# Relative attention: position scores over near keys only, the far keys' constant folded into two key arrays

**Trace summary.** One profiled execution on the slowest core, in us unless ns is written; L12 is line 12 of the kernel. 1 busy time (PEld: TensorE's weight loads), 2 busy tenths in 40 slices (PEclk: granted clock), 3 DMA queues, 4 the chain that ended last, 5 costly groups with the idle time before them and its releaser, 6 DMA issues. The chain is left out here.

```text
span 2016.9 us, 59178 instructions
## 1 busy us (share of the span) xinstructions
PE 1735.5 (86%) x21927; PEld 1431.5 (71%) x21927; DVE 1401.1 (69%) x3278; ACT 942.8 (47%) x2369; POOL 907.4 (45%) x1742
## 2 busy tenths in 40 slices
PE   5999999999979864996999999999999998566650
PEld 4888888888857754995788888778888887344330
DVE  6777777777768764766978878778878886523233
ACT  2121211121167642774677777677767775122220
POOL 3333333333114564664333545555555555555661
PEclk9999999999989976997999999999999999776775
DMA  8900000000040002223233333333333334163427
GB/s 303 138 0 0 0 0 0 0 0 0 1 177 12 22 33 59 70 72 125 54 70 65 77 73 75 72 75 82 75 74 78 74 78 104 51 173 112 125 75 260
DMA packets 312956, 147.80 MB, mean 73 GB/s; under 512 B 205143, under 2 KB 291573, under 8 KB 312309
## 3 DMA queue, kind: packets, MB, share of 16 engines
q1 hardware_dynamic: 300164, 118.58, 25.3%
q0 software_dynamic: 12544, 25.91, 3.9%
HBM read 72.23 MB, written 73.37 MB: 72 GB/s over the span
## 5 line engine op out<-in xcount | busy, mean ns | idle before, releaser
L2188 POOL DMA_INDIRECT x_slots<-rel_x,rel_at x128 | 126.6, 989 | 231.9 <-PE rel_s_ps L1735 208.3
L2336 DVE TENSOR_REDUCE rel_neg_max<-rel_s_ps 128x4 f32<-128x1020 f32 x128 | 156.1, 1220 | 95.8 <-PE rel_s_ps L1735 94.9
L535 PE MATMUL tok_main_ps<-tok_w_h,tok_feat_h 128*128 128x512 f32 x512 | 205.5, 401 | 0.5 <-DVE tok_feat_low L99 0.5
L1995 ACT ACTIVATE rel_e<-rel_s_ps,rel_neg_max 128x255 f32<-128x255 f32 x512 | 200.7, 480 | 9.1 <-DVE rel_neg_max L2336 6.1
L535 PE MATMUL tok_main_ps<-tok_w_h,tok_feat_l 128*128 128x512 f32 x512 | 200.5, 392 | 0.0
L535 PE MATMUL tok_main_ps<-tok_w_l,tok_feat_h 128*128 128x512 f32 x512 | 200.0, 391 | 0.0
L84 POOL TENSOR_TENSOR tok_q_pre<-tok_v_q,tok_v 128x128 f32 (+1 forms) x32 | 39.0, 1219 | 310.6 <-DVE tok_q L274 295.7
L1719 PE MATMUL rel_s_ps<-rel_k_h,rel_q_head_h 128*128 128x256 f32 x512 | 155.6, 304 | 0.0
L1756 PEld LDWEIGHTS rel_t_ps<-all_k_ident,rel_e 128*128 128x128 f32 x1024 | 110.2, 141 | 54.7 <-issue 53.3
L294 DVE TENSOR_TENSOR tok_prod<-tok_main_ps,tok_v 128x1024 f32<-128x1024 f32 x64 | 78.4, 1225 | 97.9 <-PE tok_main_ps L540 97.9
L1719 PE MATMUL rel_s_ps<-rel_k_h,rel_q_head_l 128*128 128x256 f32 x512 | 145.1, 283 | 0.0
(11 more groups left out here) (411 smaller groups left out, 4794.3 us busy)
## 6 DMA issues: line engine op xcount, KB each, us to landing
rel_q_rep<-q_rows SPq DMA_DIRECT2D x256, 64.0 KB
o_rows<-rel_rv SPq DMA_DIRECT2D x256, 64.0 KB
x_slots<-early_zeros SPq DMA_DIRECT2D x16, 520.0 KB, 6.3
exp_x<-x_slots SPq DMA_DIRECT2D x32, 260.0 KB
y_rows<-early_zeros SPq DMA_DIRECT2D x16, 512.0 KB, 5.8
final_y<-y_rows SPq DMA_DIRECT2D x16, 512.0 KB
exp_x<-x_slots SPq DMA_DIRECT2D x72, 65.0 KB
q_rows<-rel_qT SPq DMA_DIRECT2D x64, 64.0 KB
```

The source lines that it names most:

```text
L535: nc.tensor.matmul(main_ps[s][:, cols], feat[fk][:, s, j, :], w_p[wk][:, j, cols], start=(j == 0 and (fk, wk) == (0, 0)), stop=False)
L1995: last = nc.scalar.activation(e[u % 2][:, n, 0:L], s_ps[u % 2][:, n, 0:L], ACT.Exp, bias=neg_max[u % 2][:, n:n + 1])
L2188: nc.gpsimd.indirect_dma_start(x1_slots[:], bass.IndirectOffsetOnAxis(ap=at[n][:, k, t:t + 1], axis=0), x1[n][:, t, k, :], None).then_inc( ...
L2336: nc.vector.tensor_reduce(neg_max[u % 2][:], s_ps[u % 2][:, :, 0:L], AX.X, ALU.max, negate=True)\
```

**Starting point.**

| | before |
|---|---|
| median of three runs | 2014.61 us (2014.05 to 2016.29) |
| profiled execution | 2018.75 us, span 2016.9 us |
| TensorE matmuls busy over the span | 1735.5 us (86%) |
| VectorE | 1401.1 us (69%) |
| ScalarE | 942.8 us (47%) |
| position scores (L1735) | 4096 instructions, 141.4 us busy |
| content scores (L1719) | 1536 instructions, 445.6 us busy |
| value positions (L1770) | 6656 instructions, 128.9 us busy |

**Reference program.**

```python
H = 8; HD = 16; MAX_REL = 64 + 4
dist = jnp.clip(r[None, :] - r[:, None], -MAX_REL, MAX_REL)
idx = dist + MAX_REL
rk2 = rel_k[idx]
...
attn1 = jnp.einsum('bhqd,bhkd->bhqk', rq, rk)
attn2 = jnp.einsum('bhqd,qkd->bhqk', rq, rk2)
attn = jax.nn.softmax((attn1 + attn2) * (1.0 / math.sqrt(c)), axis=-1)
```

**Change tried.** The key-table window is cut to the keys that are nearer than 68 tokens to some query of the block. The constant rows for far keys are added to the bias of the keys instead: there are now two key arrays, one with `rel_k[0]` added, one with `rel_k[136]`, and two tables with the same row subtracted. Unit 0 reads the array of the later end, unit 3 that of the earlier end, and units 1 and 2 take keys 0 to 127 from one and keys 128 to 255 from the other, with their position scores cut in two parts at key 128.

```diff
+def near_keys(blk):
+    return max(0, BQ * blk - MAX_REL + 1), min(L, BQ * blk + BQ + MAX_REL - 1)
+
+def near_parts(blk):
+    lo, hi = near_keys(blk)
+    cut = (0, P, P, T)[blk // UB]
+    return [(end, a, b) for end, a, b in ((0, lo, min(cut, hi)), (1, max(cut, lo), hi)) if a < b]
...
+        def keys_for(k, u):
+            if u == 0:
+                return k[:, 1, :]
+            if u == NU - 1:
+                return k[:, 0, :]
+            return k[:].rearrange("p e (s c) -> p (e s) c", c=P)[:, 0:4:3, :]
...
-                                             k_p[r][kk][:],
+                                             keys_for(k_p[r][kk], u),
...
+                    if b == 0 and u == 0:
+                        pe.wait_ge(tables_made, 3)
...
                     for k in range(2):
-                        for f in range(2):
-                            n = 2 * f + k
-                            for c in range(4):
-                                off = KOFF - BQ * (UB * u + n) - QUAD * c
-                                last = nc.tensor.matmul(
-                                    s_ps[u % 2][32 * c:32 * c + 32, n, 0:L],
-                                    q_pos[r][64 * f:64 * f + 64, 8 * u + 4 * k + c].rearrange("p h i -> p (h i)"),
-                                    ktab[64 * f:64 * f + 64, off:off + L], start=False, stop=True,
-                                    skip_group_check=True)
+                        for part in range(len(near_parts(UB * u))):
+                            for f in range(2):
+                                n = 2 * f + k
+                                end, lo, hi = near_parts(UB * u + n)[part]
+                                for c in range(4):
+                                    off = KOFF - BQ * (UB * u + n) - QUAD * c
+                                    last = nc.tensor.matmul(
+                                        s_ps[u % 2][32 * c:32 * c + 32, n, lo:hi],
+                                        q_pos[r][64 * f:64 * f + 64, 8 * u + 4 * k + c].rearrange("p h i -> p (h i)"),
+                                        ktab_end[end][64 * f:64 * f + 64, off + lo:off + hi], start=False, stop=True,
+                                        skip_group_check=True)
...
-                    nc.scalar.activation(k_p[r][0][:], pa, ACT.Identity, bias=bk_sb[:]).then_inc(kh_ready, 1)
+                    for end in range(2):
+                        last = nc.scalar.activation(k_p[r][0][:, end], pa, ACT.Identity, bias=bk_end[:, end:end + 1])
+                    last.then_inc(kh_ready, 1)
...
-                    nc.vector.scalar_tensor_tensor(k_p[r][1][:], pa, bk_sb[:], k_p[r][0][:].bitcast(FP32),
-                                                   ALU.add, ALU.subtract).then_inc(kl_ready, 1)
+                    for end in range(2):
+                        last = nc.vector.scalar_tensor_tensor(k_p[r][1][:, end], pa, bk_end[:, end:end + 1],
+                                                              k_p[r][0][:, end].bitcast(FP32), ALU.add, ALU.subtract)
+                    last.then_inc(kl_ready, 1)
...
+                    nc.vector.tensor_scalar(bk_end[:], kends_sb[:], bk_sb[:, 0:1], None, ALU.add).then_inc(tables_made, 1)
+                    for end, at in ((0, 0), (1, KWIN - 1)):
+                        nc.vector.tensor_scalar(ktab_end[end][:], ktab[:], ktab[:, at:at + 1], None, ALU.subtract)\
+                            .then_inc(tables_made, 1)
```

More of the change, by code:

```diff
@@ L1452, in attention_weights @@
         "sw1": ([P, P], w["sw1"]), "sw3": ([P, P], w["sw3"]), "sw2": ([P, D], w["sw2"]),
+        "key_ends": ([P, 2], w["rel_kends"]),
         "key_table": ([P, KWIN], w["rel_ktab"]), "value_table": ([P, VWIN, HD], w["rel_vtab"])})
@@ L1466, in relative_attention @@
         x, xT, qT = m.sb("x", [P, 2, D]), m.sb("xT", [P, T]), m.sb("qT", [P, T])
-        k_p = [[m.sb(f"k{r}_{k}", [P, T], FP32R) for k in "hl"] for r in range(2)]
         v = [m.sb(f"v{r}", [P, 2, 2, H, VC]) for r in range(2)]
@@ L1552, in relative_attention @@
         spread_n, var_n, root_n, newton_n = (m.sb(n, [P, REST]) for n in "spread_n var_n root_n newton_n".split())
+        k_p = [[m.sb(f"k{r}_{k}", [P, 2, T], FP32R) for k in "hl"] for r in range(2)]
+        ktab_end = [m.sb(f"ktab_end{k}", [P, KWIN]) for k in range(2)]
+        bk_end, kends_sb, tables_made = m.sb("bk_end", [P, 2]), weights.sb["key_ends"], m.sem("tables_made")
         y_in = [m.sem(f"y_in{c}") for c in range(NCH)]
@@ L1968, in read_k @@
                         act.wait_ge(s_done, NU * (b - 1))
-                    nc.scalar.activation(k_p[r][0][:], pa, ACT.Identity, bias=bk_sb[:]).then_inc(kh_ready, 1)
+                    if b == 0:
+                        act.wait_ge(tables_made, 1)
+                    for end in range(2):
+                        last = nc.scalar.activation(k_p[r][0][:, end], pa, ACT.Identity, bias=bk_end[:, end:end + 1])
+                    last.then_inc(kh_ready, 1)
                 def read_q(b):
@@ L2290, in keys_remainder @@
                         dve.wait_ge(s_done, NU * (b - 1))
-                    nc.vector.scalar_tensor_tensor(k_p[r][1][:], pa, bk_sb[:], k_p[r][0][:].bitcast(FP32),
-                                                   ALU.add, ALU.subtract).then_inc(kl_ready, 1)
+                    if b == 0:
+                        dve.wait_ge(tables_made, 1)
+                    for end in range(2):
+                        last = nc.vector.scalar_tensor_tensor(k_p[r][1][:, end], pa, bk_end[:, end:end + 1],
+                                                              k_p[r][0][:, end].bitcast(FP32), ALU.add, ALU.subtract)
+                    last.then_inc(kl_ready, 1)
                 def queries_rest(b):
@@ L3020, in layouts @@
         "rel_ktab": rel_k[key_at, np.arange(HD)[None, :, None]].reshape(P, KWIN),
+        "rel_kends": np.tile(rel_k[[0, 2 * MAX_REL]].T, (H, 1)),
         "rel_vtab": rel_v[value_at],
```

**After the run.** Run time stayed within half a per cent, up by 0.37%.

The changed kernel is slower: 2023.7 us against 2015.25 us (21 runs each), a ratio of 1.0037 with a 95% interval of 1.0026 to 1.0049, about 7.5 us. The forecast was 1987 us, in a range of 1974 to 2004.

The account below looks back on a forecast made before the run. TensorE, 98% busy at full clock, was taken to set the time. From 2014.6 us, 34 us came off for cut position scores and 7 us were added for key copies and tables: 1987 us, range 1974 to 2004.

Parts of the forecast that it names:

- The work saved: Position scores on TensorE: end units save 0.5 us each, middle units 0.0 to 0.05; 1.05 us per batch, 34 us in all.
- the floor for an instruction: Short TensorE matmuls of the position scores: starts 16 ns apart at least, so 64 instructions take about 1.0 us.
- the rule behind the sum: Changed stretch of the loop: TensorE, 98% busy, sets the time, so its 34 us saved come off the total.
- a delay of the query projection: VectorE's second key remainder, before the query projection: up to 0.2 us per batch may become a wait; 6 us charged.
- The way to the other side that was forecast: Position scores: 32 ns per instruction whatever its columns, middle units 2.04 us, 65 us more, about 2080 us; slower given 0.06.

**Why the prediction was wrong.**

**The work saved was priced rightly.** The forecast took 0.52 us for an end unit's 32 short instructions and about 1.0 us for a middle unit's 64, against 1.02 us each before, so 1.05 us per batch. The trace shows 0.56 and 0.91 us. TensorE's own time, counted as the shortest time of each group, fell from 22.49 to 21.49 us per batch: 32 us in 32 batches, close to the 34 forecast. That the price held is in part luck. The forecast took 16 ns as the floor for an instruction, but 16 ns was a mean: the trace of the kernel before shows bursts of eight matmuls of 255 columns, 6 to 7 ns apart, with 168 to 192 ns from one burst to the next, and bursts of four of 64 columns with 35 to 60 ns between them. The 64 instructions of a middle unit start 14 ns apart on average, under that floor, and the 32 of an end unit 18 ns apart. The Trainium skill, "TensorE: Matmul & The Clock Gate", section "Part 3: Packing small matmuls — row/col tiling", says that matmuls on different tiles overlap and start about 4 ns apart; the trace agrees that they overlap, and shows 6 to 7 ns in place of 4 inside a burst; with the pauses between bursts the mean is 14 ns, and that is the price that counted here.

**The main cause: the saved microseconds came back as waits of TensorE, for other engines that were at their limit too and for its own instructions.** The waits of TensorE rose from 1.04 to 2.34 us per batch, 1.3 us for the 1.0 us saved. Two steps of the forecast failed. One is the rule behind the sum, that TensorE sets the time where it is 98% busy, so that a microsecond saved on it is one off the loop: the slots with u = 2 saved nothing. The other is a term left out: 64 instructions in place of 32 were priced by their spacing alone, and cutting the middle units in two cost 15 to 16 us against leaving them whole. Of the 1.3 us, 0.4 are stops in which TensorE waits for instructions (0.54 us per batch against 0.16), hardly any of them with u = 2; 0.6 lie in the slots with u = 2, where it waits for ScalarE or VectorE. By slot the mean went from 5.47 to 5.79 us with u = 2 and from 4.54 to 4.84 with u = 0; it fell from 7.57 to 7.31 with u = 1 and from 5.95 to 5.90 with u = 3.

**Slots with u = 2: the saving was zero, and the copies made it a loss.** Before, ScalarE finished the read that the next turn waits for 0.2 us ahead of it. A slot that TensorE could do in 0.46 us less was then held by ScalarE (even batches) and VectorE (odd ones). With the cut but only one key copy these slots took 5.47 us on average, what they took before (the median slot 0.09 us less in even batches, 0.07 us more in odd ones); with both copies 5.79. Moving one read on ScalarE and one product on VectorE, with nothing else changed, brought them to 5.32. The forecast had seen these chains and charged 6 us as a delay of the query projection; the copies alone, added to the kernel before with no score cut, cost 0.35% (1.0024 to 1.0046), 7 us. That term was well sized. What was missed is that the same slack bounds the gain, some 0.46 us per batch or 15 us, whether there are copies or not.

**Middle units: twice the instructions cost more than their spacing.** The forecast priced 64 instructions by the distance of their starts, and that price held; it left out that instructions have to be brought in. They come in 16384-byte packets of 256. From 1050 to 1650 us TensorE in the changed kernel passes no boundary of such a block less than 1.15 us after a packet has landed, and all 14 stops of over 0.3 us at a boundary end 1.15 to 1.50 us after it; the longest lasts 1.74 us. With more short groups close together a block is used up in under 5 us in 46 of 114 cases (6 of 102 before), so more packets come too late for it. Splitting the middle units in the kernel before, over the same columns, made it 0.79% slower (0.57 to 1.00%), 16 us, with boundary stalls going from 0.16 to 0.53 us per batch, 12 us in all; the other 4 us are the group itself, 1.09 us in place of 1.02. Leaving the middle units of the changed kernel uncut made it 0.76% faster, 15 us, with the stalls back at 0.17. This alone is twice the measured loss of 7.5 us. The effect also moves about: with one key copy the stalls were 0.75 us, perhaps because shorter slots use up blocks faster. And the 0.11 us that a middle unit saves on TensorE did not show with u = 0, with or without a stop: the median slot went from 4.50/4.56 to 4.55/4.65 us. In 21 of 26 of these slots the next turn starts 0.10 us after ScalarE has read the value positions, a read that the program makes it wait for; in the kernel before it was 0.10 us in odd batches already and 0.14 in even ones. So there was no slack there either.

**The outcome in one sum, from the runs.** With the end units cut and the middle units left whole (with one table for all their keys, so that their scores are not the right ones) the kernel is at 0.9961 of the one before, 8 us faster; splitting the middle units as well takes 15 us back, and that is the measured loss of 7.5 us. The 8 us themselves are what is left of 26 us: TensorE's own time in that kernel is 21.68 us per batch, 0.81 less than before. Of the missing 18 us, 7 to 8 are the copies (0.35% when added to the kernel before, 0.39% when taken out of the changed one); the rest fits the slots with u = 2, which could not get shorter.

**The way to the other side that was forecast did not happen.** It was that each instruction costs 32 ns whatever its columns, 2080 us. On average they cost 14 ns (64 in 0.91 us) to 18 ns (32 in 0.56 us).

**What stays open.** No run took both the copies and the split away, so that their costs simply add is an inference. Why a packet lands late, and why TensorE goes on only 1.15 to 1.50 us after it, is seen and not explained. That the next turn with u = 0 waits for ScalarE's read is read from the trace and the order of the program; no run isolates it. The two moves, of one read on ScalarE and one product on VectorE, were tried only together, and they made the kernel before 9 us faster too (0.9955), mostly in the slots with u = 1, so only their effect on the slots with u = 2 speaks for the cause given here.

**What to carry to other kernels.**

A busy engine at 98% sets the time only up to the slack of the others: before a saving is counted, follow, for each slot on its own, the in-order chain on every other engine that the next step waits for, and cap the saving there. On TensorE an unrolled loop of small matmuls has a second price besides the spacing of starts, the supply of instructions; trading one matmul for two shorter ones of the same columns cost 16 us here. So cut where the number of instructions stays the same (the end units) and leave the rest whole: here that was 8 us, no more than the two moves of the order alone gave the kernel before (9 us).

**What was not expected of the hardware.**

- TensorE stops at boundaries of 256 instructions in the middle of a group without any wait, for 0.3 to 1.7 us in the changed kernel, and the profile names it "issue". The record number modulo 256 gives it away.
- In even batches the slot with u = 1 takes 8.14 us where the odd one, with more work, takes 7.01: TensorE stops two or three times for 0.55 to 0.71 us in the value positions, not at a boundary. All 23 such gaps over 0.45 us from 1050 to 1650 overlap or directly follow one of GpSimd's indirect DMA instructions. In the kernel before with the two moves (VectorE's position queries ahead of the routing, ScalarE's read of the value positions ahead of the queries') 8 are left, six of them under 0.5 us, and that kernel is 9 us faster, more than the whole change was worth. Which of the two moves does it, and why, was not tried.
